# Norm and store of each block moved into the last aggregation pass, each block leaving in two transfers

## The chip, the core and the metric

The kernel runs on one core of a Trainium2 chip. The metric is the time of one execution in microseconds (us). Its engines here: TensorE (PE, and PEld for its weight loads), VectorE (DVE), ScalarE (ACT), GpSimd (POOL), which issues the indirect transfers that gather rows, and SyncE (SP), which issues the plain transfers. A "q" behind an engine's name in a row means its sequencer.

## What is computed

Four graph layers over 3125 nodes with 256 features and 53125 edges. Each is added to its input and normalised. The change touches the end of the fourth layer alone: the second relational convolution, the sum with the layer's input, the norm and the output.

```
def _layernorm(x, axis=-1, eps=1e-05):
    m = jnp.mean(x, axis=axis, keepdims=True)
    v = jnp.var(x, axis=axis, keepdims=True)
    return (x - m) / jnp.sqrt(v + eps)

def rgcn_conv(x, src, dst, edge_type, basis, comp, root, bias):
    xb = jnp.einsum('ni,bio->nbo', x, basis)
    msg = jnp.einsum('eb,ebo->eo', comp[edge_type], xb[src])
    ...
    agg = jax.ops.segment_sum(msg * norm[key][:, None], dst, num_segments=x.shape[0])
    return agg + x @ root + bias
...
h = jax.nn.relu(rgcn_conv(x, src, dst, edge_type, basis1, comp1, root1, bias1))
out = rgcn_conv(h, src, dst, edge_type, basis2, comp2, root2, bias2)
...
x = _layernorm(x + out, axis=-1)
```

## The kernel before

Nodes are held in 25 blocks of 128 (`NB`; the last block has only 53 real nodes). Edges have been sorted by target into 440 tiles of 128 (`NT`), each tile belonging to one block. With this input 428 tiles hold edges: 7 for the short block and 17 or 18 for each other one. The last 12 tiles are padding and count to the block that comes last. The blocks are taken in order of their tile counts (their rank k; `plan.order[k]` is the block), so the short block is rank 0. Four tiles make a group (`U`), so there are 110 groups.

The last pass, `aggregate_pass`, does this in each group n. POOL issues four indirect transfers (L1275), each of which brings 128 rows of 1 KB from `rel_table` into `rows`; there are five buffers (`ring`), and POOL waits until PE has done with the group that used its buffer. DVE makes the matrix `hot` of the group's tiles in two operations, a comparison (L1319) and a product with the weights (L1322); its buffers too are five, so it can be five groups ahead of PE. PE adds each tile into the block's PSUM bank (L1290). ACT copies the finished sum of a block out of PSUM (L1308) and fills the bank for a later rank (L1299). `end_of` gives the group after which a block is complete; for rank 24 it is the last group.

Each stage is a phase of its own, `core.phase()`. Within it the engines run their own programs. Behind it stand two barriers, and the next phase begins on all engines after them. `norm_and_store` is such a phase. DVE adds the sum `x` and the layer's input `y` (L1227), takes mean and variance in two steps (L1231, L1236), has ACT take the root (L1215), inverts it (L1240), and subtracts and multiplies (L1245); SP stores the block (L1205) and waits at the end (L1209) until the transfers have signalled.

Two helpers that are in use elsewhere before the change come into play. `Posts` lays down at which group of a pass the further work on each rank is written into an engine's program, by even shares of the tiles, `first = -(-(-(-g.NT * (k + 1) // g.NB)) // U)`: for ranks 0, 1, 2 that is after groups 5, 9, 14, for ranks 23 and 24 after 106 and 110. With this input ranks 0, 1, 2, 23 and 24 are complete with groups 1, 5, 10, 102 and 109. `invert_root` takes the inverse root on DVE alone, in 15 operations on one column, each of which waits for the one before (`link`):

```
def invert_root(dve, link, var, out, bits, part):
    link(dve.tensor_scalar(var, var, EPS, None, ALU.add))
    link(dve.tensor_scalar(bits[:, :], var.bitcast(I32), 1, None, ALU.arith_shift_right))
    link(dve.tensor_scalar(out.bitcast(I32), bits[:, :], -1.0, float(0x5f3759df), ALU.mult, ALU.add))
    for _ in range(4):
        link(dve.scalar_tensor_tensor(out=part[:, :], in0=out, scalar=var, in1=out, op0=ALU.mult, op1=ALU.mult))
        link(dve.tensor_scalar(part[:, :], part[:, :], -0.5, 1.5, ALU.mult, ALU.add))
        link(dve.tensor_tensor(out, out, part[:, :], ALU.mult))
```

`fused_pass` uses both in an earlier pass, in its step `measure` (L1566 to L1577), which is nearly the chain that the change writes into the last pass.

Of the kernel before, what the change touches and what calls it, by code (L numbers as in the profile page):

```python
# [17 lines left out]
P = 128  # L18
# [1167 lines left out]
def norm_and_store(core, g, x, y):  # L1186

    NB, ring = g.NB, g.LRING
    with core.phase() as s:
        value, normed = ([s.sb(f"{n}{q}", [P, D]) for q in range(ring)] for n in ("value", "normed"))  # L1190
        stats = [s.sb(f"stats{q}", [P, 6]) for q in range(ring)]
        moments = [s.sb(f"moments{q}", [P, 2]) for q in range(ring)]
        rstd = [s.sb(f"rstd{q}", [P, 1]) for q in range(ring)]
        eps = s.sb("eps", [P, 1])

        added, measured, joined, rooted, inverted, centred, go, eps_set = (
            s.sem(n) for n in ("added", "measured", "joined", "rooted", "inverted", "centred", "go", "eps_set"))
        stored = [s.sem(f"stored{q}") for q in range(ring)]
        with core.nc.Block() as block:
            @block.sync  # L1200
            def _(sp):
                def store(t):
                    n = min(P, g.N - t.n * P) if isinstance(t.n, int) else P
                    sp.wait_ge(centred, t.n + 1)
                    sp.dma_start(g.out[bass.ds(t.n * P, n), :], normed[t.q][0:n, :]).then_inc(stored[t.q], 16)  # L1205

                pipelined(sp, NB, ring, [(0, store)])
                for q in range(ring):
                    sp.wait_ge(stored[q], 16 * (NB // ring))  # L1209

            @block.scalar
            def _(act):
                def root(t):
                    act.wait_ge(joined, t.n + 1)
                    act.activation(rstd[t.q][:, :], moments[t.q][:, 1:2], ACT.Sqrt, bias=eps[:, 0:1]).then_inc(rooted, 1)  # L1215

                act.wait_ge(eps_set, 1)
                pipelined(act, NB, ring, [(0, root)])

            @block.vector  # L1220
            def _(dve):
                def block_of(a, t):
                    return a[:, bass.ds(t.n, 1), 0:D].rearrange("p o n -> p (o n)")

                def add(t):
                    wait(dve, centred, t.n - (ring - 1))
                    dve.tensor_tensor(value[t.q][:, :], block_of(x, t), block_of(y, t), ALU.add).then_inc(added, 1)  # L1227

                def measure(t):
                    dve.wait_ge(added, t.n + 1)  # L1230
                    dve.bn_stats(stats[t.q][:, :], value[t.q][:, :]).then_inc(measured, 1)  # L1231

                def join(t):
                    dve.wait_ge(measured, t.n + 1)
                    dve.sem_inc(go, 1)  # L1235
                    dve.bn_aggr(moments[t.q][:, :], stats[t.q][:, :]).then_inc(joined, 1)  # L1236

                def invert(t):
                    dve.wait_ge(rooted, t.n + 1)  # L1239
                    dve.reciprocal(rstd[t.q][:, :], rstd[t.q][:, :]).then_inc(inverted, 1)  # L1240

                def centre(t):
                    dve.wait_ge(inverted, t.n + 1)
                    wait(dve, stored[t.q], t.i * 16)
                    dve.tensor_scalar(normed[t.q][:, :], value[t.q][:, :], moments[t.q][:, 0:1], rstd[t.q][:, 0:1],  # L1245
                                      ALU.subtract, ALU.mult).then_inc(centred, 1)
# [1081 lines left out]
```

## Time and profile before

| what | value |
|---|---|
| median of 3 executions | 6637.45 us (6635.18 to 6648.09) |
| the profiled execution, its own time | 6645.83 us |
| its span, first to last instruction | 6644.0 us |
| busy in the span: POOL, PE, DVE, ACT | 4477.0, 4254.4, 3136.9, 1817.5 us |
| mean granted clock of TensorE | 0.814 of full speed |

The profiled execution is one single run; its time lies 8.4 us above the median of the runs. Its span is 1.8 us shorter than its time. Busy shares are means over many stages with different limits, so they say little about the last one; for this change the stretch from 6024 us to the end is what is to be read.

### The profile page before, as it was taken

Reading aid. Unit: us, or ns where it says so; the run is one execution under the profiler, and the core shown is the slowest. Engines: PE = TensorE matmul, PEld = TensorE weight load, DVE = VectorE, ACT = ScalarE, POOL = GpSimd, SP = SyncE. Lnnn points to the kernel's source line nnn. Section 1 sums busy time; section 2 is a strip of 40 time slices with the busy share of each in tenths; the row PEclk is TensorE's granted clock in tenths of the full one; section 3 lists DMA queues with packets and bytes.
Section 4 is the critical chain, followed back from the end, with each engine's and each line's share of the span. In section 5 each row is a group of like instructions: output and inputs, shape, how many; then the busy total and the mean of one; then the engine's idle time right before and its main releaser. Section 6 shows DMA issues by size and latency. Waiting matters only on the chain. (4 is left out here: it accounts for less than half of the span.)

```text
span 6644.0 us, 75988 instructions
## 1 busy us (share of the span) xinstructions
PE 4254.4 (64%) x20490; PEld 2971.7 (45%) x20491; DVE 3136.9 (47%) x6389; ACT 1817.5 (27%) x4089; POOL 4477.0 (67%) x4302
## 2 busy tenths in 40 slices
PE   3000788888776666567697555555567878885554
PEld 2000566666544454456495333333344445553433
DVE  9500455555458888867635232232234434442223
ACT  1000566666535555367464000000000000000000
POOL 3777777777648888545410777677777757776775
PEclk6555899999888989899899667678789889887776
DMA  3112222222136666545201555555556644444333
GB/s 86 45 53 53 68 72 73 72 72 73 30 117 207 213 210 211 146 137 148 83 1 39 169 162 164 150 161 164 152 180 201 202 132 153 148 147 104 101 99 93
DMA packets 450732, 812.01 MB, mean 122 GB/s; under 512 B 144428, under 2 KB 300041, under 8 KB 443916
## 3 DMA queue, kind: packets, MB, share of 16 engines
q0 software_dynamic: 209664, 564.32, 29.9%
q1 hardware_dynamic: 240780, 244.09, 11.6%
q8 instruction: 151, 2.47, 0.2%
q14 instruction: 137, 1.12, 0.1%
HBM read 650.48 MB, written 157.63 MB: 122 GB/s over the span
## 5 line engine op out<-in xcount | busy, mean ns | idle before, releaser
L1455 POOL DMA_INDIRECT p_rows<-table,idx_s x1320 | 1286.7, 975 | 572.8 <-issue 377.1
L1500 PE MATMUL p_psA<-p_rows,p_hot 128*128 128x256 bf16 (+1 forms) x4840 | 937.5, 360 | 721.5 <-DMA p_rows<-table,idx_s 537.8
L1500 PEld LDWEIGHTS p_psA<-p_rows,p_hot 128*128 128x128 bf16 (+1 forms) x4840 | 642.4, 138 | 989.0 <-issue 837.3
L570 POOL DMA_INDIRECT rec_s<-p_rec_out,p_row_s x416 | 453.9, 1091 | 222.8 <-issue 126.2
L654 PE MATMUL p_psW<-p_wf,p_upto 128*128 128x256 f32 x1760 | 477.2, 432 | 137.8 <-DVE p_upto L803 136.9
L584 POOL DMA_INDIRECT p_space<-h_table,p_space x440 | 473.9, 1077 | 134.1 <-issue 134.1
L1739 POOL DMA_INDIRECT p_kg<-kv_table,edge_d x440 | 424.0, 964 | 189.5 <-issue 110.2
L1455 POOL DMA_INDIRECT p_rows<-rel_table,edge_d x440 | 429.1, 975 | 181.6 <-issue 128.8
L1275 POOL DMA_INDIRECT p_rows<-rel_table,edge_d x440 | 439.1, 998 | 163.0 <-issue 131.3
L1876 DVE TENSOR_REDUCE sums<-p_psM 128x8 f32<-128x1024 f32 x440 | 518.0, 1217 | 4.0 <-PE p_psM L1802 3.3
L376 POOL DMA_INDIRECT rec_d<-edge_d,norm x416 | 409.4, 984 | 155.9 <-issue 126.2
L654 PEld LDWEIGHTS p_psW<-p_wf,p_upto 128*128 128x128 f32 x1760 | 374.5, 218 | 286.9 <-ACT p_psW L707 204.9
L1290 PE MATMUL p_psA<-p_rows,p_hot 128*128 128x256 f32 x880 | 330.1, 540 | 253.2 <-DMA p_rows<-rel_table,edge_d 232.1
L1529 ACT ACTIVATE sums<-p_psA,inv_degree 128x256 f32<-128x256 f32 x75 | 35.6, 474 | 1639.4 <-PE p_psA L1500 1639.4
L1802 PE MATMUL p_psM<-p_splitT,p_choose 128*128 128x256 bf16 x1760 | 308.2, 305 | 266.1 <-DVE sums L1876 262.9
L811 DVE SCALAR_TENSOR_TENSOR p_space<-p_psW,p_space 128x256 f32<-128x256 f32 x440 | 182.6, 478 | 448.4 <-DMA p_space<-h_table,p_space 440.0
L1290 PEld LDWEIGHTS p_psA<-p_rows,p_hot 128*128 128x128 f32 x880 | 225.4, 268 | 358.1 <-issue 316.5
L1973 POOL TENSOR_TENSOR p_val<-p_val 128x1024 f32<-128x1024 f32 x110 | 210.2, 1912 | 241.7 <-ACT p_val L1961 241.7
L1555 DVE COPY p_xT<-p_psT 128x256 f32<-128x256 f32 x125 | 53.0, 424 | 615.2 <-PE p_psT L1473 615.2
L1802 PEld LDWEIGHTS p_psM<-p_splitT,p_choose 128*128 128x128 bf16 x1760 | 162.2, 106 | 336.2 <-DVE sums L1876 288.5
L1594 DVE COPY p_o<-p_psO 128x512 f32<-128x512 f32 x200 | 138.4, 692 | 347.7 <-PE p_psO L1487 347.7
L630 PE MATMUL p_psW<-ident 128*128 128x512 bf16 x2 | 1.0, 607 | 470.8 <-DVE p_work L798 470.8
(342 smaller groups left out, 8825.6 us busy)
## 6 DMA issues: line engine op xcount, KB each, us to landing
v_sorted<-p_kg SPq DMA_DIRECT2D x110, 512.0 KB
p_val<-v_sorted SPq DMA_DIRECT2D x110, 512.0 KB, 3.7
rel_table<-p_o SPq DMA_DIRECT2D x50, 1024.0 KB
p_rows<-table,idx_s POOLq DMA_INDIRECT x1320, 3.1
p_space<-rec_s SPq DMA_DIRECT2D x110, 136.0 KB, 2.1
p_rows<-rel_table,edge_d POOLq DMA_INDIRECT x880, 2.8
p_rec_out<-edge_attr SPq DMA_DIRECT2D x103, 128.0 KB, 2.3
table<-p_o SPq DMA_DIRECT2D x50, 192.0 KB
```

The lines of the kernel that those rows point to most:

```text
L376: pool.indirect_dma_start(g.rec_d_rows, bass.IndirectOffsetOnAxis(ap=g.row_d[:, j:j + 1], axis=0), g.rec_all[:, j, :], None).then_inc(sem, 16)
L570: pool.indirect_dma_start(g.rec_s_rows, bass.IndirectOffsetOnAxis(ap=row_s[:, n * U + u:n * U + u + 1], axis=0), rec_out[q][:, u, :], None ...
L584: pool.indirect_dma_start(msg[q][:, u, :], None, table, bass.IndirectOffsetOnAxis(ap=rec_i[q][:, u, S_IDX:S_IDX + 1], axis=0))\
L654: step = pe.matmul(psW[r][:, u, :], hid[t.q][:, k, (2 * r + u) * P:(2 * r + u + 1) * P], wf2[:, k, :], start=False, stop=(k == KT - 1), sk ...
L1275: pool.indirect_dma_start(rows[q][:, u, :], None, table, bass.IndirectOffsetOnAxis(ap=idx(n * U + u), axis=0))\
L1290: step = pe.matmul(psA[:, bass.ds(at[u], D)], hot[t.q][:, u, :], rows[t.q][:, u, :], start=False, stop=True, skip_group_check=True)
L1455: pool.indirect_dma_start(rows[q][:, u, :], None, table, bass.IndirectOffsetOnAxis(ap=idx(n * U + u), axis=0))\
L1500: step = pe.matmul(psA[:, bass.ds(at[u], D)], hot[q][:, u, :], rows[q][:, u, c * D:(c + 1) * D], start=False, stop=(c == terms - 1), skip_ ...
L1739: pool.indirect_dma_start(kg[q][:, u, :], None, kv_table, bass.IndirectOffsetOnAxis(ap=g.edge_d[:, j, D_SRC:D_SRC + 1], axis=0))\
L1802: last = pe.matmul(psM[k % 2][:, h, :], choose[:, k % 2 * (H // 2) + h, :], splitT[n % SR][:, tiles, :].rearrange("p u n -> p (u n)"), sta ...
L1876: dve.tensor_reduce(best[:, k % 2 * (H // 2):(k % 2 + 1) * (H // 2), at:at + half], psM[k % 2][:, :, :].rearrange("p h (u n) -> p h u n", ...
L1973: pool.tensor_tensor(v, v, bc(val[q][:, :, D:D + H], 3, HD), ALU.mult).then_inc(weighed, 1)
```

## The change

The two functions `norm_and_store` and `aggregate_pass` go, and `last_pass` takes their place. Its gathers, `hot` operations, matrix products, bank fills and drains are those of `aggregate_pass`. The differences, with line numbers of the changed kernel:

- ACT drains a block into `acc` at its rank instead of into `to` at its block.
- DVE's program is written out in full instead of as a loop. At the place that `Posts` gives, `finish(k)` adds, measures, inverts and norms the block of rank k, and copies the result into `to` as well.
- SP stores each normed block in two transfers: rows 0 to 52 (`few` is 53) to the block's own place, rows 53 to 127 to the place of `other`, which is the same block, except for the short block, where it is block 0. Behind all blocks SP waits for the stores, stores rows 53 to 127 of block 0 again from `to`, and waits for that.
- The phase of `norm_and_store` and the barriers between the phases are gone, and so are ACT's roots.

```
+            def _(sp):
+                sp.wait_ge(placed, 1)
+                for k in range(NB):
+                    q = k % 2
+                    b = block_of_rank(core.nc, g, plan, SPE, k)
+                    other = load_one(core.nc, SPE, place, k, 0, NB - 2)
+                    sp.wait_ge(centred, k + 1)
+                    sp.dma_start(g.out[bass.ds(b * P, few), :], normed[q][0:few, :]).then_inc(stored[q], 16)
+                    sp.dma_start(g.out[bass.ds(other * P + few, P - few), :], normed[q][few:P, :]).then_inc(stored[q], 16)
+                for q in range(2):
+                    sp.wait_ge(stored[q], 32 * len(range(q, NB, 2)))
+                sp.wait_ge(kept, NB)
+                sp.dma_start(g.out[few:P, :], to[few:P, 0, :]).then_inc(again, 16)
+                sp.wait_ge(again, 16)
...
-                    act.activation(flat(to)[:, bass.ds(b * D, D)], psA[:, k % NBK * BANK:k % NBK * BANK + D], ACT.Copy)\
-                        .then_inc(drained, 1)
+                    act.activation(acc[:, k, 0:D], psA[:, k % NBK * BANK:k % NBK * BANK + D], ACT.Copy).then_inc(drained, 1)
...
+                def finish(k):
+                    q, b = k % 2, block_of_rank(core.nc, g, plan, DVE, k)
+                    dve.wait_ge(drained, k + 1)
+                    if k:
+                        dve.wait_ge(centred, k)
+                    dve.tensor_tensor(value[:, :], acc[:, k, 0:D], flat(plus)[:, bass.ds(b * D, D)], ALU.add).then_inc(added, 1)
+                    dve.wait_ge(added, k + 1)
+                    dve.bn_stats(stats[:, :], value[:, :]).then_inc(measured, 1)
+                    dve.wait_ge(measured, k + 1)
+                    dve.sem_inc(go, 1)
+                    dve.bn_aggr(moments[:, :], stats[:, :]).then_inc(joined, 1)
+                    dve.wait_ge(joined, k + 1)
+                    invert_root(dve, link, moments[:, 1:2], rstd[:, :], bits, part_f)
+                    if k >= 2:
+                        dve.wait_ge(stored[q], 32 * (k // 2))
+                        dve.wait_ge(kept, k - 1)
+                    dve.tensor_scalar(normed[q][:, :], value[:, :], moments[:, 0:1], rstd[:, 0:1], ALU.subtract, ALU.mult)\
+                        .then_inc(centred, 1)
+                    dve.wait_ge(centred, k + 1)
+                    dve.tensor_copy(flat(to)[:, bass.ds(b * D, D)], normed[q][:, :]).then_inc(kept, 1)
+
+                for n in range(AHEAD):
+                    make_hot(n)
+                link(dve.tensor_copy(order_f[:, :], plan.order[:, :]))
+                link(dve.tensor_scalar(whole[:, :], order_f[:, :], float(NB - 1), None, ALU.is_lt))
+                link(dve.tensor_tensor(place[:, :], order_f[:, :], whole[:, :], ALU.mult))
+                dve.sem_inc(placed, 1)
+                for n in range(posts.places):
+                    if n + AHEAD < groups:
+                        make_hot(n + AHEAD)
+                    for _, k in posts.after(n):
+                        finish(k)
...
-        aggregate_pass(core, g, sums, by_relation(1), by_target, loc_d, g.by_dst, g.norm, g.x)
-        norm_and_store(core, g, g.x, x3)
+        last_pass(core, g, sums, by_relation(1), by_target, loc_d, g.by_dst, g.norm, x3, g.x)
```

The first place is DVE at the end of the pass. Before, its program there is the last `hot` pair, the branch out of the phase and the branch into the next, and the norm pipeline (`nodes` is the drained sum, `big` the layer's input):

```order
L1319 TENSOR_TENSOR p_hot<-iota,edge_d 128x512
L1322 TENSOR_TENSOR p_hot<-p_hot,norm 128x512
L1267 UNCONDITIONAL_BRANCH
L1220 UNCONDITIONAL_BRANCH
L1248 MEMSET p_eps 128x1
L1227 TENSOR_TENSOR p_value<-nodes,big 128x256
L1231 BN_STATS p_stats<-p_value 128x6
```

In the changed kernel the same engine has, between the last `hot` pair and the end of its program, the whole chain of rank 24 (the chain of rank 23 stands four pairs earlier, ahead of this piece):

```order
L1592 COPY nodes<-p_normed 128x256
L1568 TENSOR_TENSOR p_hot<-iota,edge_d 128x512
L1571 TENSOR_TENSOR p_hot<-p_hot,norm 128x512
L170 TENSOR_LOAD order_d
L1578 ISA
L1578 TENSOR_TENSOR p_value<-sums,big 128x256
L1580 BN_STATS p_stats<-p_value 128x6
L1583 BN_AGGR p_moments<-p_stats 128x2
L1242 TENSOR_SCALAR p_moments<-p_moments 128x1
L1243 TENSOR_SCALAR p_bits<-p_moments 128x1
L1244 TENSOR_SCALAR p_rstd<-p_bits 128x1
```

The load of the block's number from `order_d`, the add and the measuring now follow a `hot` pair directly, with no branch between; 24 more such chains stand between earlier pairs.

The second place is SP at the end of its program. Before:

```order
L121 COMPARE_AND_BRANCH
L1205 DMA out<-p_normed 128x256 x4
L1205 DMA out<-p_normed 53x256
L1199 UNCONDITIONAL_BRANCH
```

and in the changed kernel:

```order
L170 TENSOR_LOAD order_d
L170 TENSOR_LOAD p_place
L1507 ISA
L1507 DMA out<-p_normed 53x256
L1508 ISA
L1508 DMA out<-p_normed 75x256
L1512 DMA out<-nodes 75x256
L1498 UNCONDITIONAL_BRANCH
```

Where the program ended with one store of 53 rows, it now ends with two stores of the last rank and a third of 75 rows behind them.

## Rows read from the trace of the kernel before

**Rows 1.** The page's first part: busy time, share, instructions.

```profile
span 6644.0 us, 75988 instructions
PE 4254.4 (64%) x20490; PEld 2971.7 (45%) x20491; DVE 3136.9 (47%) x6389; ACT 1817.5 (27%) x4089; POOL 4477.0 (67%) x4302
```

**Rows 2.** Stages by window: last pass, gap, norm stage.

```profile
core 0: us, PE busy (x) PEld busy (x) DVE busy (x) ACT busy (x) POOL busy (x), PEclk, DMA share, GB/s
6024.00:6609.00 585.00, 331.77 (x884) 225.82 (x884) 152.17 (x220) 18.66 (x49) 439.09 (x440) 0.73 0.37 99
6609.70:6610.50 0.80, 0.00 (x0) 0.00 (x0) 0.00 (x0) 0.02 (x1) 0.00 (x0) 0.50 0.00 0
6610.50:6644.00 33.50, 0.00 (x0) 0.00 (x0) 28.37 (x126) 7.36 (x25) 0.00 (x0) 0.50 0.29 96
```

**Rows 3.** POOL's gathers of the last pass, line L1275.

```profile
L1275 POOL DMA_INDIRECT p_rows<-rel_table,edge_d x440: 942/946/1453, 6024.6 to 6596.5; - x147
  issue: 131.3, 431
  PE p_psA L1290: 2.4, 8
DMA to landing us min/median/max: 2.7/2.8/5.4
```

**Rows 4.** The timeline, end of the last pass: start, us, engine, line.

```profile
6570.45 0.69 DVE L1319 TENSOR_TENSOR p_hot<-iota,edge_d 128x512 f32<-128x512 f32 x1 [2.21 <-PE p_psA L1290]
6570.62 1.34 POOL L1275 DMA_INDIRECT p_rows<-rel_table,edge_d  x1 [0.30 <-issue]
6571.18 0.69 DVE L1322 TENSOR_TENSOR p_hot<-p_hot,norm 128x512 f32<-128x512 f32 x1
...
6592.12 3.78 PE L1290 MATMUL p_psA<-p_rows,p_hot 128*128 128x256 f32 x8 [3.08 <-DMA p_rows<-rel_table,edge_d]
...
6596.45 0.95 POOL L1275 DMA_INDIRECT p_rows<-rel_table,edge_d  x1 [0.30 <-issue]
...
6605.38 3.78 PE L1290 MATMUL p_psA<-p_rows,p_hot 128*128 128x256 f32 x8 [2.78 <-DMA p_rows<-rel_table,edge_d]
6609.34 0.38 ACT L1308 ACTIVATE nodes<-p_psA 128x256 f32 x1 [41.98 <-PE p_psA L1290]
```

**Rows 5.** The timeline, end of the norm stage, and SP's last wait.

```profile
6638.63 0.41 DVE L1245 TENSOR_SCALAR p_normed<-p_value,p_moments,p_rstd 128x256 f32<-128x256 f32 x1
6639.07 0.29 SPq L1205 DMA_DIRECT2D out<-p_normed  x1
...
L1209 SPq EVENT_SEMAPHORE  x2: 28/28/28, 6640.3 to 6643.1; - x2
```

**Rows 6.** SP's stores of the norm stage, line L1205.

```profile
L1205 SPq DMA_DIRECT2D out<-p_normed x25: 292/333/448, 6613.3 to 6639.1; - x25
DMA to landing us min/median/max: 1.7/1.7/1.7
```

**Rows 7.** The timeline of DVE, one chain of the earlier `fused_pass`.

```profile
5002.88 0.42 DVE L1566 TENSOR_TENSOR p_value<-p_psO,nodes 128x256 f32<-128x256 f32 x1 [1.67 <-PE p_psO L1487]
5003.34 0.43 DVE L1569 BATCH_NORM_STATS2 p_stats<-p_value 128x6 f32<-128x256 f32 x1
...
5004.13 0.15 DVE L1383 TENSOR_SCALAR p_moments<-p_moments 128x1 f32<-128x1 f32 x1
...
5004.70 0.22 DVE L1387 SCALAR_TENSOR_TENSOR p_part<-p_rstd,p_moments 128x1 f32<-128x1 f32 x1
...
5005.14 0.16 DVE L1389 TENSOR_TENSOR p_rstd<-p_rstd,p_part 128x1 f32<-128x1 f32 x1
...
5007.25 0.41 DVE L1575 TENSOR_SCALAR p_value<-p_value,p_moments,p_rstd 128x256 f32<-128x256 f32 x1
5007.78 0.29 DVE L1577 COPY big<-p_value 128x256 f32 x1
```

**Rows 8.** Windows of three passes: last, the one before, the `fused_pass` of Rows 7.

```profile
6024.00:6600.00 576.00, 325.56 (x871) 221.78 (x872) 152.17 (x220) 18.66 (x49) 439.09 (x440) 0.73 0.37 100
5440.00:6016.00 576.00, 465.94 (x1448) 299.23 (x1447) 225.43 (x358) 17.74 (x46) 423.14 (x434) 0.88 0.48 143
4849.00:5384.00 535.00, 425.31 (x1955) 255.79 (x1952) 253.67 (x725) 20.46 (x43) 405.29 (x422) 0.89 0.64 198
```

**Rows 9.** DVE's loads of a block's number, line L170.

```profile
L170 DVEq TENSOR_LOAD <-order_s x50: 300/314/1283, 4860.7 to 5415.1; - x50
```

**Rows 10.** The waits: who waited for whom, us, times, longest.

```profile
PE p_psA L1290 <- DVE p_hot L1322: 21.1, 12, 2.0
```

More of the change, by code:

```diff
@@ L1183, in _ @@
                 pipelined(dve, NB, ring, steps)
[L1186 to L1246, printed above, removed]
-                dve.memset(eps[:, :], EPS).then_inc(eps_set, 1)
-                pipelined(dve, NB, ring, [(2, add), (0, invert), (1, join), (2, measure), (0, centre)])
```

128 lines of the change are left out of this document (70 added, 58 removed).

## Prediction

> **What bounds the kernel now.** The page's first part gives the frame: 6644.0 us of span, no engine busy for more than two thirds of it [rows 1]. The change touches only what begins at 6024 us, so I read that stretch alone, first by windows [rows 2]: the last pass takes 585 us with POOL busy for 439 us of them; then come 0.8 us in which nothing works (the barriers), and 33.5 us in which PE and POOL do nothing and DVE is busy for 28.4 us. That stage is what the change moves into the pass.
>
> Then the pass itself. POOL issues 440 gathers, one takes 0.946 us (median) and 0.30 us of issue follows (131.3 us in 431 times); it waits for PE's buffers only 2.4 us in all [rows 3]. So POOL sets the pace, one group in about 4 × 1.25 = 5.0 us or a little more, and everything else follows it. DVE works for 152.17 us in the 585 [rows 2], that is 1.4 us of a group's 5.3, and waits for the rest. At the end the pace is another one: POOL starts its last gather at 6596.45, yet PE begins the last group at 6605.38, waiting for the gathered rows, and needs 3.78 us for it; ACT drains the last block from 6609.34 to 6609.72 [rows 4]. Between 6592.12 and 6605.38 PE does two groups in 13.3 us, 6.6 each: the last twelve tiles are padding, and their rows land later than POOL issues them. Behind 6609.72 nothing can start before the last block, so all that counts is (a) the path from 6609.72 to the end, and (b) whether the pass still reaches its last drain at the same time.
>
> **(a) The path behind the last drain.** Before it is 6644.0 − 6609.72 = 34.3 us. After the change only rank 24 is left to be done there; the other 24 blocks have been normed and stored during the pass. Its steps:
>
> - From the drain to the add. The number of the block is loaded before the wait (0.31 us, [rows 9]), so it lies under it. What stays is a signal from one engine to another; from DVE's last norm (6639.04) to SP's issue (6639.07) it is 0.03 us [rows 5]. I take 0.1.
> - DVE's chain. The earlier pass has the same one: from the start of the add to the end of the norm, 5002.88 to 5007.66, is 4.8 us, of which the 15 one-column operations are about 3.1 (5004.13 to 5007.25) [rows 7]. There is nothing beside which to hide these: DVE does one chain alone, where the pipeline of before had a block every 1.1 us with ACT's help. I take 4.8.
> - SP's two issues. The first occupies SP for 0.33 us [rows 6], so the second starts 0.4 us after the norm.
> - The signal of the second. Here two rows differ: a store's data have landed 1.7 us after issue [rows 6], but SP's last wait is over only at 6643.1, for a store issued at 6639.07 [rows 5]: 4.0 us. The wait is what counts: 4.0.
> - The third store. It waits for the second, so it adds a whole round of its own: 4.0 and 0.1 for the issue. The copy into `to` that it also waits for ends 0.4 us after the norm (5008.07 against 5007.66, [rows 7]) and is hidden under the second store's round; without that cover it would cost 0.4.
> - From the last wait to the end of the span: 6643.1 to 6644.0, 0.9 [rows 5].
>
> Sum: 0.1 + 4.8 + 0.4 + 4.0 + 4.1 + 0.9 = 14.3 us in place of 34.3, a gain of 20.0. Were a store's round 1.7 us instead of 4.0, it would be 24.6; with 5 us for each round, 18.
>
> The Trainium skill, "SBUF — State Buffer", section "The DMA setup-cost knee", says that every transfer pays a roughly fixed 2 us, mostly completion latency. The row above does not agree: 4.0 us. By the page's figure the two rounds would take 4 us instead of 8, and the gain would be an estimated 24; I go by the row.
>
> **(b) What moves into the pass.** 25 chains on DVE. One is 5.2 us with its copy [rows 7], plus 0.3 for the load of the number [rows 9]: 25 × 5.5 = 138 us, beside the 152 of the `hot` pairs, in 585 us. A chain fills the idle time of one to one and a half groups. It does not keep PE waiting: when DVE reaches the chain of rank k at place n, it has made the matrices up to group n + 2, and could make that last one only when group n − 3 was done. Rank k is complete by then (ranks 1, 23: place 9 and 106, complete with 5 and 102), so the wait for the drain is over, and PE has four or five groups of matrices, over 20 us of work at the pace of the gathers, against a chain of 5.5. If this cover were gone, each chain would cost up to 5.5 us, 130 in all. Rank 24 alone waits for a drain with no `hot` pair behind it. SP has nothing else to do in the pass; two issues and two loads in 24 us cost nothing. The wait for `stored` two ranks back is long over. The stores add 25 × 128 KB to 440 × 128 KB of gathers, with the transfer engines at 0.37 busy [rows 2]; the pass before this one writes 25 blocks of 1 MB from SP's queue beside the same gathers with 0.48 busy, and its POOL is no slower [rows 8]. Three operations on 25 columns at the start of the pass, well under 1 us, lie beside the first gathers. Nothing.
>
> What does cost is POOL. Of its gathers some take longer: the one at 6570.62 takes 1.34 instead of 0.95 us, with DVE's `hot` operations at 6570.45 and 6571.18 on top of it [rows 4]. In sum: 439.09 − 440 × 0.946 = 22.9 us in this pass, where DVE does 220 operations of 0.69 us on two inputs in SBUF: 0.104 us of POOL for each. As POOL is the pace, this goes to the end one to one. What is a chain's price? In the pass of [rows 7], 94 `hot` operations and 23 chains stretch POOL by 405.29 − 422 × 0.946 = 6.1 us together [rows 8], so a chain costs at most 6.1 / 23 = 0.27 us; most of it is more likely the `hot` operations'. Its add reads PSUM, though, while the new one reads two tiles in SBUF, as the `hot` operations do, and so may cost up to 0.104. Bounds for 25 chains: 0 below, 25 × (0.27 + 0.10) = 9.2 above. I take 0.08 each, 2 us. The Trainium skill, "SBUF — State Buffer", section "SBUF: two separate sides", says of the ports that DVE and GpSimd share that whoever has them holds them for its whole instruction and the other blocks. By this the operations of a chain that use them would each stop POOL in full where they meet; the row shows a stretch of 0.39 us, of 1.38 us of DVE work.
>
> A second effect has no sign that I can give: the place of the `hot` operations against POOL's gathers decides how often they meet. The pass before, with 105 pairs of the same shape, has 423.14 − 434 × 0.946 = 12.6 us of stretch where this one has 22.9 [rows 8]. The chains shift a quarter of the pairs by some us. That may be worth ±5; I take 0.
>
> **Sum.** −20.0 + 2 = −18 us on the profiled execution: 6645.83 becomes 6627.8, the span 6626. That execution is 8.4 us above the median; the same 18 us taken from the median 6637.45 give **6619.5 us**, 0.27% less. What a measurement of this kernel can tell from no change is about 0.2%, 13.3 us, so the forecast is not far beyond it.
>
> **The rivals.**
>
> 1. *The tail goes, as worked out (70%).* Path of 14.3, POOL's stretch 0 to 9, the pairs' shift ±5, rounds of a store 1.7 to 5 us: −30 to −6, most likely −24 to −12. Its own range: 6610 to 6628.
> 2. *The gain is eaten to within the measurement (20%).* POOL's stretch at its upper bound, 9.2 us, or the pairs meet POOL more often by 5 us or more, and the runs themselves scatter by 13 us (6635 to 6648): −20 + 9 + 5 = −6, 6631. For it: the pass is POOL's in every group. Against it: the 6.1 us of the pass that has such chains already.
> 3. *POOL is held by the chains (5%), the other side.* If the two-input operations, the copy and the one-column ones among them stopped POOL in full, a chain would cost 0.42 + 0.29 + 4 × (0.22 + 0.16) = 2.2 us [rows 7], 25 of them 56, and the kernel would end at −20 + 56 = +36, 6673. It decides from 20 / 25 = 0.8 us for each chain on. Against it: at most 0.27 in [rows 8]. By the page named above on the shared ports this is how it would be if every meeting blocked POOL to the end; the traces bear that out for a sixth of DVE's time at most (22.9 of 152).
> 4. *More than worked out (5%).* The pairs fall as in the pass before and POOL wins 10 us back: −28, 6609.
>
> That the chains are hidden is the same in all of them. That the change would do nothing at all is excluded, since the stage behind the pass has PE and POOL idle for 33.5 us [rows 2] and 24 of 25 blocks do leave it.
>
> **Range and chances.** 8 times in 10: from 6606 (rival 4 and the scatter of the median) to 6632 (rival 2). Faster by over 0.2%: most of the first case, and the fourth, 0.74. Within 0.2%: the rest of the first and the second, 0.21. Slower: 0.05.
>
> **What would show it.** In the changed kernel's trace: a last drain within some 3 us of 6609.7 less the difference of the passes' starts; from there about 14.3 us to the end, with DVE's chain 4.8, and two waits of SP of about 4 us each, one behind the other. POOL's 440 gathers busy for 437 to 448 us; over 455 would point to rival 3. PE's wait for `p_hot` not much above its 21.1 us [rows 10], and DVE's wait for `drained` only at rank 24. I am wrong if the last drain comes 7 us or more later, if the third store's round is far from 4 us, or if other stages, which the change doesn't touch, differ by more than the effect.

## The result, and the profile after

| kernel | runs | median, us | lowest to highest | ratio to before (95% interval) |
|---|---|---|---|---|
| before | 7 | 6635.18 | 6632.66 to 6648.09 | |
| changed | 7 | 6620.53 | 6613.11 to 6629.51 | 0.9975 (0.9963 to 0.9987) |

The change makes the kernel 0.25% faster, 14.7 us by the medians. The forecast was 6619.5 and 18 us less. The profiled execution of the changed kernel took 6629.51 us, the slowest of its seven.

The rows that answer to [rows 1] and [rows 2], the page's first part and two windows, the last pass and all that is behind its last drain:

```profile
span 6627.8 us, 75954 instructions
PE 4227.5 (64%) x20428; PEld 2959.4 (45%) x20491; DVE 3213.9 (48%) x6766; ACT 1809.0 (27%) x4064; POOL 4491.2 (68%) x4302
```

```profile
6029.00:6616.00 587.00, 331.79 (x883) 227.10 (x882) 254.94 (x703) 19.05 (x50) 441.04 (x440) 0.73 0.39 104
6616.00:6627.80 11.80, 0.00 (x0) 0.00 (x0) 4.33 (x20) 0.00 (x0) 0.00 (x0) 0.50 0.07 18
```

DVE's busy time in the pass has gone from 152 to 255 us, POOL's only from 439.1 to 441.0, and the stretch in which PE and POOL do nothing has shrunk from 33.5 us to 11.8. POOL's gathers (line L1522) with what they wait for, then the timeline from the last group on, then SP's first instruction behind its last wait, in the rows that answer to [rows 3], [rows 4] and [rows 5]:

```profile
L1522 POOL DMA_INDIRECT p_rows<-rel_table,edge_d x440: 942/947/1465, 6029.4 to 6603.3; - x147
  PE p_psA L1537: 4.0, 13
```

```profile
6611.65 3.78 PE L1537 MATMUL p_psA<-p_rows,p_hot 128*128 128x256 f32 x8 [2.98 <-DMA p_rows<-rel_table,edge_d]
...
6615.52 0.39 ACT L1555 ACTIVATE sums<-p_psA 128x256 f32<-128x256 f32 x1 [41.38 <-PE p_psA L1537]
6616.04 0.42 DVE L1578 TENSOR_TENSOR p_value<-sums,big 128x256 f32<-128x256 f32 x1 [28.88 <-ACT sums L1555]
...
6620.40 0.41 DVE L1589 TENSOR_SCALAR p_normed<-p_value,p_moments,p_rstd 128x256 f32<-128x256 f32 x1
6620.94 0.29 DVE L1592 COPY nodes<-p_normed 128x256 f32 x1
6620.98 0.27 SPq L1507 DMA_DIRECT2D out<-p_normed  x1
6621.47 0.33 SPq L1508 DMA_DIRECT2D out<-p_normed  x1
6625.21 0.34 SPq L1512 DMA_DIRECT2D out<-nodes  x1
```

```profile
L1498 SPq COMPARE_BRANCH  x1: 33/33/33, 6626.8 to 6626.8; - x1
```

Read from these: the pass, from POOL's first gather to the end of the last drain, takes 6615.91 − 6029.4 = 586.5 us, before it was 6609.72 − 6024.6 = 585.1. The tail, from there to the end, is 6627.8 − 6615.9 = 11.9 us, before 34.3. Together −21.0 us, in one trace of each. The medians of the runs differ by less, 14.7 us, with an interval of 8.6 to 24.6. The pass itself began 4.8 us later than in the trace of before, behind stages that the change doesn't touch, and −21.0 + 4.8 = −16.2 is the difference of the two spans.

In the tail the first steps are as forecast: 0.1 us to the add, 4.8 of chain. SP issues the second store 0.7 us after the norm's end, and its wait behind that issue is 3.7 us. But the third store, issued at 6625.21, is over by 6626.8: 1.6 us, where the forecast had 4.0. That the same queue answers once after 3.7 us and once after 1.6 has to be explained first.

### The profile page after: what moved, and what is told of

It reads as the page before. It is cut to its first block and busy times, and to the rows that moved or that the text cites. A ratio compares the mean times of both kernels' runs of the same rounds, so it can differ in the third digit from the quotient of the medians.

```text
span 6627.8 us, 75954 instructions
## 1 busy us (share of the span) xinstructions
PE 4227.5 (64%) x20428; PEld 2959.4 (45%) x20491; DVE 3213.9 (48%) x6766; ACT 1809.0 (27%) x4064; POOL 4491.2 (68%) x4302
## 5 line engine op out<-in xcount | busy, mean ns | idle before, releaser
L1314 POOL DMA_INDIRECT p_rows<-table,idx_s x1320 | 1292.7, 979 | 569.3 <-issue 374.0
L1359 PE MATMUL p_psA<-p_rows,p_hot 128*128 128x256 bf16 (+1 forms) x4840 | 922.3, 357 | 738.9 <-DMA p_rows<-table,idx_s 548.5
L1314 POOL DMA_INDIRECT p_rows<-rel_table,edge_d x440 | 430.2, 978 | 179.7 <-issue 127.4
L1522 POOL DMA_INDIRECT p_rows<-rel_table,edge_d x440 | 441.0, 1002 | 161.4 <-issue 129.8
```

The costliest lines, as they stand in the source:

```text
L1314: pool.indirect_dma_start(rows[q][:, u, :], None, table, bass.IndirectOffsetOnAxis(ap=idx(n * U + u), axis=0))\
L1359: step = pe.matmul(psA[:, bass.ds(at[u], D)], hot[q][:, u, :], rows[q][:, u, c * D:(c + 1) * D], start=False, stop=(c == terms - 1), skip_ ...
L1522: pool.indirect_dma_start(rows[q][:, u, :], None, table, bass.IndirectOffsetOnAxis(ap=idx(n * U + u), axis=0))\
```

## The experiments

All kernels of this study take the loaded numbers against which ACT and PE wait in the aggregation passes through a bit mask:

```
-    return load_one(nc, ACTE, plan.ends, k, 1, g.NT // U + 1)
+    return load_one(nc, ACTE, plan.ends, k, 1, g.NT // U + 1) & 127
...
-        skip_runtime_bounds_check_because="the sort has made them from the number of blocks")[1][0]
+        skip_runtime_bounds_check_because="the sort has made them from the number of blocks")[1][0] & 31
```

It costs a register operation at each such wait, so the first run is the changed kernel with the mask alone and serves as control. The kernel before and the changed one of the result have no mask; the ratios of the kernels of the study are to the kernel before without it. The measures are taken from one trace of each kernel: "start" is POOL's first gather of the last pass, "POOL" the busy time of its 440 gathers, "pass" and "tail" as above. All are us.

| kernel | start | POOL | pass | tail |
|---|---|---|---|---|
| before | 6024.6 | 439.1 | 585.1 | 34.3 |
| changed | 6029.4 | 441.0 | 586.5 | 11.9 |
| `before_masked` | 6016.7 | 434.9 | 581.3 | 34.3 |
| `changed_again` (control) | 6016.2 | 442.0 | 586.2 | 11.9 |
| `only_last_chain` | 6012.1 | 441.5 | 586.2 | 11.9 |
| `chain_twice` | 6016.9 | 437.3 | 581.9 | 11.9 |
| `whole_stores` | 6012.2 | 440.9 | 586.6 | 9.4 |
| `no_copy_no_third` | 6011.8 | 442.7 | 587.8 | 10.3 |
| `three_stores` | 6020.0 | 441.7 | 587.2 | 10.3 |
| `last_root_on_act` | 6015.2 | 442.1 | 587.1 | 9.5 |
| `hot_by_tile` | 6010.0 | 420.5 | 566.1 | 11.9 |
| `root_and_three` | 6020.6 | 441.3 | 587.4 | 7.9 |
| `hot_root_three` | 6021.4 | 419.5 | 566.1 | 7.8 |
| `hot_both_root_three` | 6012.7 | 420.8 | 567.1 | 7.9 |

### The control, and how far the rest wanders

**`changed_again`**, the mask alone.

> The changed kernel as it is, but with a bit mask on the two kinds of loaded number against which ACT and PE wait in the aggregation passes (one register operation more for each; the other kernels of this study have it too), as the control of the study. Both theories: from the last drain to the end 11.9 us as in the first trace of the changed kernel, POOL's first gather of the last pass to the last drain's end 585 to 588 us (586.5 in that trace), the time within 0.2% of the changed kernel's. It also shows how much the start of the last pass, 6024.6 us in the trace of before and 6029.4 in that of the changed kernel, wanders when nothing ahead of it differs: my theory is that the 4.8 us between them are scatter, so this start lies anywhere within some 6 us of 6029 (a constant shift of all passes by the mask aside); the rival, that the change itself moves it, would put it within 1 us of 6029.4.

Measured: pass 586.2, tail 11.9, 6620.74 us median of 10 runs, ratio 0.9979 (0.9969 to 0.9988). The start is 6016.2, 13 us before that of the first trace, so neither expectation (within 6 us of 6029, within 1 us of 6029.4) holds. Over the twelve kernels of the study it lies between 6010.0 and 6021.4, although all but the last are alike up to there. So stages ahead of the pass scatter by some 10 us from run to run, and the 4.8 us between the first two traces can't be put down to the change. Those two, the only ones without the mask, start later than all twelve; that may be the mask's doing or chance, and was not settled. The tail, on the other hand, is the same to 0.1 us in every kernel that has the same one.

**`before_masked`**, the mask in the kernel before.

> The kernel before with nothing but the bit mask on the loaded wait values that every kernel of this study has. Theory: a register operation lies beside POOL's pace, so its time is within 0.2% of the kernel before; pass 585, tail 34.3. Rival, that the mask itself costs or gains some us over the five passes that use it, and part of what the control shows is its doing: beyond 0.2%.

Measured: 0.9991 (0.9982 to 1.0), 10 runs; tail 34.3 as before. Its pass is 581.3 us, 3.9 less than before, with POOL busy for 4.2 us less. Half right: the time stays within 0.2%, but the pass is not 585, and the mask may give some us, as the interval reaches 1 only at its edge. One trace can't tell whether it is the mask or scatter.

This pair with the mask on both sides is a second, weaker measurement of the change. By the traces the tail is 22.4 us shorter and the pass 4.9 longer, −17.5 us together. By the ratios, 0.9979 against 0.9991, the change gives about 0.12%, 8 us, and with an interval of 0.1% on each it is hardly told from nothing. The result itself, with the mask on neither side, is clear of 1.

### What do the chains cost the pass?

**`only_last_chain`**: DVE runs the chain of rank 24 only, and SP stores that rank alone; 24 of the 25 output blocks are not written.

```
-                        finish(k)
+                        if k == NB - 1:
+                            finish(k)
```

> Leaves out the chains and stores of ranks 0 to 23, so 24 of the 25 output blocks aren't written; rank 24's chain, its two stores and the third one stay. Theory: the 24 chains cost POOL about 1.4 to 2 us in the pass (the copies alone stretched gathers by 1.1 us), so POOL's first gather to the last drain's end falls from about 586.5 to about 585, and the tail stays at 11.9. Rival, that chains cost the pass clearly more but the hot pairs happened to meet POOL less often in the changed kernel: the stretch falls by 4 us or more. Rival, that they cost nothing: unchanged within 1 us.

Measured: pass 586.2 and POOL 441.5, against 586.2 and 442.0 in the control. Taking 24 chains and 48 stores away gives nothing; the third expectation holds, mine of 1.4 to 2 us doesn't show. So the chains are not what makes this pass 4.9 us longer than that of `before_masked` either; what does was not found.

**`chain_twice`**: a second chain on scratch tiles ahead of each of 24.

```
+                        if k < NB - 1:
+                            rehearse(k)
                         finish(k)
```

> Does the chain of ranks 0 to 23 twice, once on scratch tiles, so DVE has 5.5 us more in each of 24 places and some 430 us of work in the pass. Theory: the cover of four to five groups of ready matrices holds, PE is not late, and POOL pays once more what a chain costs, so first gather to last drain is 1.5 to 4 us longer than in the control. Rival, that the chains are already at the edge of the cover: PE begins to wait for the matrices, and the pass becomes 10 us or more longer.

Measured: pass 581.9, POOL 437.3. In this trace the pass with doubled chains is 4.3 us *shorter*. The six kernels of the table whose last pass has the control's DVE program but for the chain of rank 24 (the changed one itself, the control, `whole_stores`, `three_stores`, `last_root_on_act`, `root_and_three`) lie between 586.2 and 587.4, so 581.9 is outside their scatter; it is one trace all the same, and the kernels before with and without the mask differ by 3.8. The wait of PE for the matrices did not grow (14.4 us against 25.2 in the control), so the cover of four to five groups holds for twice the work. But the price of a chain, as I had it, 1.5 to 4 us more for 24, doesn't show; what shows has the other sign. POOL's line and one of DVE's in the two kernels, by lines of the pass:

```profile
L1522 POOL DMA_INDIRECT p_rows<-rel_table,edge_d x440 | 442.0, 1004 | 162.0 <-issue 130.7 <-POOLq L80 28.3 <-PE p_psA L1537 3.0
```

```profile
L1524 POOL DMA_INDIRECT p_rows<-rel_table,edge_d x440 | 437.3, 994 | 160.5 <-issue 130.1 <-POOLq L80 26.7 <-PE p_psA L1539 3.7
```

```profile
DVE p_hot L1570 <- PE p_psA L1539: 149.9, 45, 5.9
```

The first row is the control's, the second that of the doubled chains; the third, from the waits of the latter, is the one in which DVE waits for PE before a `hot` pair: 45 times instead of 86 in the changed kernel. A pair that follows a chain starts when the chain ends, not when PE frees a buffer, and so at another moment of POOL's 1.25 us round. That explanation was not tested by itself, but what the pairs cost POOL was:

**`hot_by_tile`**: the matrices of the last pass in four operations on 128x128 with numbers per partition.

```
-                    dve.tensor_tensor(hot[q][:, :, :], bc(g.iota[:, :], 1, U), bc(loc[:, c], 2, P), ALU.is_equal)\
-                        .then_inc(marked, 1)
-                    dve.wait_ge(marked, n + 1)
-                    dve.tensor_tensor(hot[q][:, :, :], hot[q][:, :, :], bc(weight[:, c], 2, P), ALU.mult).then_inc(hotted, 1)
+                    for u in range(U):
+                        j = n * U + u
+                        step = dve.tensor_scalar(hot[q][:, u, :], g.iota[:, :], loc[:, j:j + 1], weight[:, j:j + 1],
+                                                 ALU.is_equal, ALU.mult)
+                    step.then_inc(hotted, 1)
```

> In the last pass only, each group's matrices are made by four operations of 128x128, each with the column and the weight as one number per partition (compare, then multiply), instead of by two operations of 128x512 with two inputs in SBUF. Theory: what stretches POOL's gathers is DVE's operations with two SBUF inputs (and copies) lying over the start of a gather; the norm operation with numbers per partition lay over twelve such starts in the trace without any stretch. So POOL's busy time falls from about 441 us towards 440 x 0.946 = 416, and first gather to last drain from 586 to 563 to 568. Rival, that any DVE work of this length stretches POOL: busy time stays within 5 us of 441, and the pass with it. Second rival: POOL gets faster, but the pass is then held by the transfers themselves: busy falls and the pass stays over 580.

Measured: POOL 420.5, pass 566.1, so 20.1 us less than the control, almost all of the stretch. By lines of the pass:

```profile
L1522 POOL DMA_INDIRECT p_rows<-rel_table,edge_d x440 | 420.5, 956 | 161.3 <-issue 130.1 <-POOLq L80 27.5 <-PE p_psA L1537 3.7
...
L1570 DVE TENSOR_SCALAR p_hot<-iota,edge_d,norm 128x128 f32<-128x128 f32 x440 | 124.5, 365 | 296.2 <-PE p_psA L1537 290.6 <-PEq L80 5.1 <-DVE p_place L1599 0.2
```

The matrices take DVE 124.5 us instead of 152.4 and hardly lie in POOL's way: a gather takes 956 ns in the mean instead of 1004. POOL's own waits for PE are no shorter (3.7 us, 3.0 in the control), so the gain is that of the gathers. This settles both questions of part (b): POOL's pace bounds the pass nearly one to one (21.5 us less busy, 20.1 us less pass), and most of the stretch, with or without chains, comes from DVE's pairs of 128x512.

Is it that the new operations have one SBUF input, or that they are short? The traces, read gather by gather, point to the second. In the fourteen traces 992 gathers of this pass began when an operation of a `hot` pair had been running for 0.06 us or more and went on for another 0.15 us at least. Every one was stretched, and ended 0.82 us after that operation did. [rows 4] has one: the operation ends at 6571.14, the gather at 6571.96; the pair's second operation, from 6571.18 on, lies over the rest of the gather and adds nothing. So POOL waits, in full, for the operation that it finds running, and gets in before the next one. An operation of 0.69 us costs it up to 0.5 us. The new operations, 0.34 us long, do the same once they have been running for 0.12 us: in the three traces that have them, 64 of 72 such gathers were stretched. But they last half as long and so cost 0.13 us at most:

```profile
6136.69 1.11 DVE L1570 TENSOR_SCALAR p_hot<-iota,edge_d,norm 128x128 f32<-128x128 f32 x4 [5.32 <-PE p_psA L1537]
6137.58 1.04 POOL L1522 DMA_INDIRECT p_rows<-rel_table,edge_d  x1 [0.30 <-issue]
```

Of the 4.3 us of stretch left in `hot_by_tile`, 3.2 are of 12 gathers that ended so after the add of a chain, which has two SBUF inputs, and 0.9 of 15 that ended so after a new operation. No experiment kept the form and changed the length, or the other way round, so how the 20 us divide between form and length is not shown. The expectation's number is right, its reason is not borne out. The Trainium skill, "SBUF — State Buffer", section "SBUF: two separate sides", names the instructions that hold the shared ports, those in a 2-port mode or with two SBUF inputs; the traces agree with it for the pairs, the adds and the measuring operation (L1580 in the changed kernel, one SBUF input), which was running in the same way at 41 gathers and stretched none. The copy of the normed block and the new operations have one SBUF input too and did stretch gathers; by the page they would be in a 2-port mode, which no row here shows.

### What is the tail made of?

**`whole_stores`**: ranks 1 to 24 stored in one transfer of 128 rows.

```
+                    if k == 0:
...
+                    else:
+                        sp.dma_start(g.out[bass.ds(b * P, P), :], normed[q][:, :]).then_inc(stored[q], 16)
```

> Ranks 1 to 24 are stored in one transfer of 128 rows each (good for this input alone, where the short block is rank 0, which keeps its two transfers). Theory: SP's wait in the tail is the 53-row store's, whose rows go out one behind the other at about 25 GB/s, not a round that every store has; a whole block's data were on their way 1.7 us after issue in the trace of before. So from the last norm's end to the issue of the third store it takes about 2 us instead of 4.4, and the tail falls from 11.9 to about 9.5. Rival, the one the prediction used, that a store waited for takes 4 us whatever its shape: the wait stays near 4, and the tail falls by the second issue alone, 0.5.

Measured: tail 9.4. The timeline of SP at its end (start, us):

```profile
6603.90 0.33 SPq L1511 DMA_DIRECT2D out<-p_normed  x1
6605.63 0.40 SPq L1515 DMA_DIRECT2D out<-nodes  x1
```

The whole block is signalled 1.7 us after issue, where the split one needed 4.2 from its first issue. What the transfers move, 40 slices of the 4.3 us behind the first issue in the changed kernel, and of 1.8 us in this one:

```profile
GB/s 0 0 0 0 0 0 0 19 10 10 19 19 67 48 76 114 105 114 210 48 0 10 29 19 29 19 29 19 29 19 29 19 29 19 29 19 19 0 0 0
```

```profile
GB/s 0 0 0 0 0 0 0 0 0 0 0 0 0 0 0 0 0 0 137 228 296 341 341 364 364 341 228 182 69 23 0 0 0 0 0 0 0 0 0 0
```

In the first, the 75 rows pass in the middle, and a trickle of about 25 GB/s goes on for 1.7 us behind them: the 53 rows. In the second the 128 rows are through in half a microsecond at up to 364 GB/s. The Trainium skill, "DMA: Bandwidth & Descriptors", section "Why a DMA increments its semaphore by 16 and not by 1", gives the rule: a transfer is spread over the largest number of engines, up to 16, that divides its outer dimension. Worked out by it, 53, a prime, gives one engine, 75 gives 15, 128 and 48 give 16. The traces don't show the number of engines, but the times and rates agree: 128 rows at up to 364 GB/s and 53 at about 25, a factor of 15, and 53, 75 and 128 rows signalled 4.2, 1.6 and 1.7 us after issue.

**`three_stores`**: the 53 rows as 48 and 5.

```
-                    sp.dma_start(g.out[bass.ds(b * P, few), :], normed[q][0:few, :]).then_inc(stored[q], 16)
+                    sp.dma_start(g.out[bass.ds(b * P, 48), :], normed[q][0:48, :]).then_inc(stored[q], 16)
+                    sp.dma_start(g.out[bass.ds(b * P + 48, few - 48), :], normed[q][48:few, :]).then_inc(stored[q], 16)
```

> The 53 rows in two transfers, 48 and 5, then the 75 rows; good for any input. Theory: 53 rows go over one of the 16 transfer engines, 48 rows over all 16 and 75 over 15, so what was 3.7 us from the second issue to the end of the wait becomes about 1.7 behind the last of three issues; the issue of a third costs 0.5, so from the norm's end to the third-store wait's end 2.9 instead of 4.4, and the tail is about 10.5 instead of 11.9. Rival, that it is not the 53 but having several stores in flight that makes the wait: three in flight wait as long or longer, the tail is 12 or more.

```profile
6612.28 0.32 SPq L1507 DMA_DIRECT2D out<-p_normed  x1
6612.79 0.31 SPq L1508 DMA_DIRECT2D out<-p_normed  x1
6613.30 0.33 SPq L1509 DMA_DIRECT2D out<-p_normed  x1
6614.92 0.34 SPq L1513 DMA_DIRECT2D out<-nodes  x1
```

Measured: SP's timeline shows three issues 0.5 us apart and 1.6 us behind the last; tail 10.3. One issue more and the path is 1.6 us shorter. Three in flight are signalled 1.6 us behind the last issue, as one of 75 rows alone is, so the rival is out.

**`no_copy_no_third`**: no copy of the normed block, no third store.

```
-                sp.wait_ge(kept, NB)
-                sp.dma_start(g.out[few:P, :], to[few:P, 0, :]).then_inc(again, 16)
-                sp.wait_ge(again, 16)
...
-                    dve.wait_ge(centred, k + 1)
-                    dve.tensor_copy(flat(to)[:, bass.ds(b * D, D)], normed[q][:, :]).then_inc(kept, 1)
```

> Leaves out the copy of each normed block into the resident tile and SP's third store behind all others, with its wait (rows 53 to 127 of block 0 are then what its own two stores wrote). Theory: the third store's round is 1.6 us in the traces, plus its issue side, so the tail falls from 11.9 to about 10.2. Rival, the prediction's step as it stood, a round of 4 us: to about 7.9. On POOL: its gathers were stretched by 1.1 us where copies lay over them, but leaving out all chains moved nothing, so first gather to last drain stays at 586 within 2 us; the rival, that copies cost what the trace puts down to them, is 585 and can't be told from it.

Measured: tail 10.3, so the third store and its wait are worth 1.6 us. The pass is 587.8, 1.6 longer than the control's, without any copy in it: the 1.1 us by which copies stretched gathers in POOL's rows did not go away with them, as far as one trace can tell.

**`last_root_on_act`**: the root of rank 24 on ACT.

```
+                    if k < NB - 1:
+                        invert_root(dve, link, moments[:, 1:2], rstd[:, :], bits, part_f)
+                    else:
+                        dve.wait_ge(rooted, 1)
+                        link(dve.reciprocal(rstd[:, :], rstd[:, :]))
...
+                act.wait_ge(joined, NB)
+                act.activation(rstd[:, :], moments[:, 1:2], ACT.Sqrt, bias=eps[:, 0:1]).then_inc(rooted, 1)
```

> For rank 24 alone, ACT takes the square root and DVE inverts it, as the norm stage of before did; the other 24 chains stay on DVE. Theory: the 15 one-column operations took 3.1 us of the tail; the root on ACT is 0.3, the inversion 0.16, the two signals between engines 0.05 to 0.2 each, so 0.7 in all, and the tail falls from 11.9 to about 9.5. Rival, that ACT must first load the root's table on the path, as it only copied before: 1 us or more of it comes back, and the tail is 10.5 or longer.

```profile
6603.52 0.18 DVE L1588 BATCH_NORM_AGGREGATE p_moments<-p_stats 128x2 f32<-128x6 f32 x1
6603.80 0.29 ACT L1562 ACTIVATE p_rstd<-p_moments,p_eps 128x1 f32<-128x1 f32 x1 [1.46 <-DVE p_moments L1588]
6604.20 0.17 DVE L1594 RECIPROCAL p_rstd<-p_rstd 128x1 f32<-128x1 f32 x1 [0.50 <-ACT p_rstd L1562]
6604.40 0.41 DVE L1598 TENSOR_SCALAR p_normed<-p_value,p_moments,p_rstd 128x256 f32<-128x256 f32 x1
```

Measured: tail 9.5. The timeline shows 0.7 us from the end of the moments to the norm, where the fifteen operations and the way to them took 3.2. No load of a table appears between the drain and the root.

### Together

**`root_and_three`**

> The changed kernel with rank 24's root on ACT and the 53 rows stored as 48 and 5. Theory: the two shorten different pieces of the tail, 2.4 and 1.6 us, so the tail is about 7.9 and the time about 4 us below the changed kernel's, a ratio to before of 0.9975 less 0.0006; the interval may not part it from the changed kernel's. Rival, that the shorter chain makes the stores collide with something and only one of the two is seen: tail 9.4.

Measured: tail 7.9, 6617.85 us median of 5, ratio 0.9962 (0.9948 to 0.9975). The two savings add up. The intervals of this and of the changed kernel overlap.

**`hot_root_three`**

> The same, and the matrices of the last pass by tile. Theory: pass 566, tail 7.9: together 44 to 46 us below before, 6590 us, a ratio of 0.9932. Rival, that the single profile of the kernel with the matrices by tile was a lucky one: the ratio is 0.996 or more.

Measured: pass 566.1, tail 7.8, 6597.23 us median of 5, ratio 0.9931 (0.9918 to 0.9945). The second profile repeats the first one's pass to the tenth.

**`hot_both_root_three`**, in `fused_pass` as well where it has weights.

> The same, with the matrices by tile in the weighted pass before the last one too. That pass has 12.6 us of stretch in its gathers in the trace of before. Theory: if POOL's pace bounds it as it does the last pass, it gets up to 12 us shorter, and the time is 6578 to 6584, a ratio of 0.9914 to 0.992. Rival, that its products of 128x512 for each block hold it at PE, where a faster POOL only waits: 6590, as the kernel above.

Measured: 6588.44 us median of 5, ratio 0.9918 (0.9904 to 0.9931). The ratio is in the range expected, the time 4 us above it, as the kernel before had a higher median here (6641.42) than in the first result. The gathers of that weighted pass, from first to last start: 5430.2 to 5992.1 in `hot_root_three`, here 5431.5 to 5982.3, so 11.1 us less in the trace (line L1314 in both):

```profile
L1314 POOL DMA_INDIRECT p_rows<-rel_table,edge_d x440: 942/946/1054, 5431.5 to 5982.3; - x147
```

The longest gather there is now 1.05 us; it was 1.46. The median is 8.8 us lower than that of `hot_root_three`, and the two intervals overlap a little, so this step is shown by the trace more firmly than by the times. This is the fastest kernel of the study, 0.8% under the one before; up to 0.18% of that may be the mask's.

## Why the prediction came out right, point by point

- **The frame.** That the stage behind the pass can be hidden but for one block, and that what counts is the path behind the last drain and POOL's pace, is what the traces show. Time 6620.5 against 6619.5, and the ratio's interval clear of 1. Even so the bound of 0.2% lies inside the interval. That the two times agree to 1 us is luck: the forecast took 18 us from a median of three runs, 6637.45, and the median of seven was 6635.18; the traces show 21.0 us less, the runs 14.7. What was right is the range and where the time goes.
- **The tail: the size was off by 2.4 us, in one term.** Forecast 14.3, measured 11.9. The start of the add, the chain of 4.8 and the end (1.0 for 0.9) came out as forecast. The second issue came 0.7 us after the norm instead of 0.4 and the wait behind it was 3.7 instead of 4.0, which cancel. That this wait was sized nearly right was luck too: it was laid to the second store, of 75 rows, and was that of the first, of 53. The step that failed is "The third store ... adds a whole round of its own: 4.0". It took 1.6 us, and so one of the prediction's own signs of being wrong, a third round far from 4 us, came true. I had read 4.0 us as what any store takes until its wait is over, while the row it came from, the last store of before, happened to be the one of 53 rows, and the row of the 1.7 us landing stood beside it and was that of the whole blocks. `whole_stores` and `three_stores` show that the count of rows decides, and not by size: 1.7 us for 128, 1.6 for 75, and 4.2 for 53, the fewest. The 2 us of the Trainium skill ("SBUF — State Buffer", section "The DMA setup-cost knee"), which I set aside for 4.0, was nearer for every store but the 53-row ones.
- **The cover of the chains.** Right, and by a wide margin: PE waited for the matrices for 14.4 us with twice the work, 25.2 in the control and 27.7 without the 24 chains.
- **What the chains cost POOL.** The sum had +2 and the pass was 1.4 longer, but the agreement is worth nothing: without the chains the pass is as long as with them, and in the one trace with twice as many it is shorter. The "second effect", to which I gave no sign and ±5, is larger than the chains' own price: without the matrices by tile the passes of the study lie between 581.3 and 587.8 us. The chains' own price shows where the pairs are gone: 3.2 us of stretch behind 25 adds, 0.13 us each, against the 0.10 that I gave as the add's most. Why the second effect falls one way in one kernel and the other way in another was not settled. One count in this part is wrong and changes no bound: the pass of [rows 7] has 103 `hot` operations in its window, not 94.
- **POOL as the pace.** Right: 21.5 us less of gathers gave 20.1 us less of pass.
- **Rivals.** POOL held by the chains (rival 3) is out, since doubling them cost nothing; in the traces no gather was stretched by a one-column operation. The gain eaten within the measurement (rival 2) needed POOL's stretch at its bound of 9 us and the pairs to cost 5 more; both together were 1.4 without the mask and 4.9 with it. Rival 4, the pairs giving back, did not happen in the changed kernel; `chain_twice`, with −4.3 us in one trace, suggests that it can. The range of rival 1 has a slip: its own terms at their worst, −18 + 9 + 5, give −4 and not −6.
- **The rest of the program.** What I gave as a way to be wrong, other stages differing by more than the effect, nearly applied to the single traces: over all fourteen the pass starts anywhere in 20 us. Only the runs together, and the pass and tail measured within a trace, are worth comparing.

## What to carry to other kernels

- Before taking a duration for a transfer from a row, look at the shape that the row had. A split that cuts a block at 53 rows costs 2.5 us at the end of a program against a whole block; cutting the 53 once more, at 48, gives 1.6 of them back.
- A stage that has been moved under another engine's pace is paid for only by what is left behind it; that path (here one chain of dependent one-column operations and two rounds of stores) is worth shortening by tenths, and such tenths added up: 11.9 to 7.9.
- Where GpSimd issues the gathers that set the pace, how long each of VectorE's operations holds them up matters more than their number: the same matrices in four operations of 0.34 us instead of two of 0.69 took 20 us from a pass of 586. By the medians that is more than the change under study gave (20.6 us from `root_and_three` to `hot_root_three`, 14.7 for the change), by the traces about as much (20.1 and 21.0).

## What the runs showed that I had not expected

- A store of 53 rows of 1 KB takes 4.0 us until its signal, 4.2 with one of 75 rows issued behind it; one of 75 rows takes 1.6 and one of 128 rows 1.7.
- A gather issued by GpSimd waited in full for the `hot` operation of VectorE that it found running at its start, and ended 0.82 us after it; one that began later, over the rest of the gather, cost nothing.
- With 24 chains of 5.2 us doubled on VectorE, the pass was 4.3 us shorter in the one trace taken.
- DVE's comparison and product by numbers per partition, four operations of 128x128 in 1.13 us (124.5 / 110), is faster than the pair of 128x512 operations in 1.39 us (152.4 / 110), although it has twice as many instructions.
